# LSTM stage of a four-layer graph network: where the rounding of the next group's convolution stands among the steps of the current one

**Profile.** How to read it: one execution, slowest core, us unless ns; L and a number is a source line. 1 busy time by engine, 2 the same in 40 slices (tenths; PEclk the granted TensorE clock), 3 DMA queues, 4 the chain that set the end, 5 groups by cost and what they waited for, 6 DMA issues and landing times. The chain is left out here.

```text
span 1153.6 us, 16500 instructions
## 1 busy us (share of the span) xinstructions
PE 1049.9 (91%) x5405; PEld 873.3 (76%) x5405; DVE 842.3 (73%) x2098; ACT 592.4 (51%) x1158; POOL 84.7 (7%) x98
## 2 busy tenths in 40 slices
PE   5899999999999999996799888989998998999896
PEld 5777878777877777785688536868987996898685
DVE  6745767677776776767988677568877887686877
ACT  2333535253525344433445674576677668563854
POOL 0002020201102020202000001100010010000000
PEclk9999999999999999998799998999999999999988
DMA  7000000000000000000020100000010010001001
GB/s 192 10 1 1 1 0 0 0 0 0 0 0 0 0 0 0 1 0 1 1 64 0 11 0 1 1 0 1 1 38 1 1 38 1 1 1 37 1 1 37
DMA packets 27556, 12.74 MB, mean 11 GB/s; under 512 B 7152, under 2 KB 26480, under 8 KB 27504
## 3 DMA queue, kind: packets, MB, share of 16 engines
q1 hardware_dynamic: 27504, 12.09, 4.1%
HBM read 7.89 MB, written 4.19 MB: 10 GB/s over the span
## 5 line engine op out<-in xcount | busy, mean ns | idle before, releaser
L872 DVE TENSOR_TENSOR Y<-bank_a,Y 128x512 f32<-128x512 f32 x48 | 33.1, 689 | 87.9 <-PE bank_a L44 87.9
L1593 ACT ACTIVATE Y<-bank_a,gate_bias 128x512 f32<-128x512 f32 (+2 forms) x156 | 76.2, 566 | 34.2 <-PE bank_a L1730 33.9
L745 ACT ACTIVATE Y<-Y,neg_max 128x512 f32<-128x512 f32 x64 | 46.1, 721 | 79.2 <-DVE neg_max L913 77.1
L1593 ACT ACTIVATE Y<-bank_b,gate_bias 128x512 f32<-128x512 f32 (+2 forms) x156 | 76.0, 566 | 13.5 <-PE bank_b L1730 12.9
L1599 ACT ACTIVATE Y<-s_c 128x512 f32<-128x512 f32 (+2 forms) x88 | 45.5, 517 | 61.7 <-DVE s_c L1864 44.9
L169 POOL TENSOR_TENSOR ln_rstd<-ln_var,pow_half 128x8 f32<-128x8 f32 (+1 forms) x24 | 39.4, 1642 | 505.2 <-DVE ln_var L163 505.2
L177 ACT ACTIVATE Y<-X,ln_shift,ln_rstd 128x128 f32 (+1 forms) x128 | 51.0, 481 | 34.9 <-POOL ln_shift L171 34.9
L576 PE MATMUL bank_b<-ident,Y 128*128 128x128 f32 x320 | 48.0, 288 | 15.4 <-DVE Y L933 8.3
L576 PE MATMUL bank_a<-ident,Y 128*128 128x128 f32 x384 | 54.5, 278 | 5.6 <-ACT Y L177 2.5
L42 PE MATMUL bank_a<-x_t_hi,R_hi 128*128 128x512 f32 x144 | 57.1, 397 | 0.0
L44 PE MATMUL bank_a<-x_t_hi,R_lo 128*128 128x512 f32 x144 | 57.0, 396 | 0.0
(11 more groups left out here) (420 smaller groups left out, 3241.4 us busy)
## 6 DMA issues: line engine op xcount, KB each, us to landing
X<-in_x_dram SPq DMA_DIRECT2D x16, 256.0 KB, 4.0
out_dram<-X SPq DMA_DIRECT2D x16, 256.0 KB, 2.6
adj_rows<-in_adj_dram SPq DMA_DIRECT2D x1, 1024.0 KB, 6.0
Y<-in_L_gnn_Whh_dram SPq DMA_DIRECT2D x1, 768.0 KB, 8.1
w_raw<-in_L_gnn_W_dram SPq DMA_DIRECT2D x2, 128.0 KB, 2.2
wg_raw<-in_L_gnn_Wg_dram SPq DMA_DIRECT2D x2, 64.0 KB, 2.1
bg_raw<-in_L_gnn_bg_dram SPq DMA_DIRECT2D x2, 64.0 KB, 2.8
w_raw<-in_L_gnn_w_dram SPq DMA_DIRECT2D x1, 64.0 KB, 5.2
```

The lines of the kernel that those rows point to most:

```text
L745: act.activation(probs[:, nt, :], scores[:, nt, :], ACT.Exp, bias=neg_max[:, b, nt:nt + 1], scale=-1.0, accum_out=row_sum[:, b, nt:nt + 1] ...
L1593: act.activation(dst, src, ACT.Tanh if g == CELL else ACT.Sigmoid, bias=gate_bias[:, p - 1, g:g + 1]).then_inc(s.gates_read, 1)
```

**Starting point.**

- time, median of 3 runs: 1152.77 us
- the profiled execution: its own time, its span: 1155.55 us, 1153.6 us
- mean granted TensorE clock: 0.972 of full speed
- PE busy: 1049.9 us (91%)
- DVE busy: 842.3 us (73%)
- ACT busy: 592.4 us (51%)
- chain that ended last: PE 25%, DVE 10%, ACT 4% of the span

**Reference program.**

```python
h = maximum(layernorm(x), 0)
h = relu(einsum('ts,bsh->bth', adj, h @ Wg0 + bg0))      # graph convolution 0
h = relu(einsum('ts,bsh->bth', adj, h @ Wg1 + bg1))      # graph convolution 1
for p in range(1, 5):                                     # windows of 1, 2, 3, 4 nodes
    nw = 512 // p
    wins = h[:, :nw * p].reshape(16 * nw, p, 128)
    last = lstm_last(Wih[p-1], Whh[p-1], bih[p-1], bhh[p-1], wins)
    h = h.at[:, arange(nw) * p + p - 1].set(last)         # last node of each window
x = x + h

# one LSTM step; gates i, f, g, o
g = x_t @ Wih.T + h @ Whh.T + bias
c = sigmoid(f) * c + sigmoid(i) * tanh(g)
h = sigmoid(o) * tanh(c)
```

**Change tried.** Three places, all in the last stage.

1. ACT: `agg` (rounding of the filled bank) is issued right behind the unit's gates and tanh, ahead of `copy_evens`. The `hi` copies of even nodes of both streams now stand together behind stream 1's unit 2; stream 0's stood ahead of stream 1's unit 2 until now.
2. DVE: `agg` (the remainder) is issued inside `lstm_h`, ahead of the other stream's `lstm_cell` and of the remainder of `h`; it stood behind both.
3. PE: in the four units that wait for `drained`, the forget gate's input product comes after that of the output gate.

```diff
@@ scalar engine, turn
                     for s, n in ORDER:
                         lstm_step(s, u, n)
-                        if n == 2:
-                            copy_evens(s, u, hi_of)
+                        if ahead and (s.number, n) in FILL:
+                            agg(s, u + 1, AGG_0, 0, (FILL[s.number, n],))
+                        if n == 2 and s is s1:
+                            copy_evens(s0, u, hi_of)
+                            copy_evens(s1, u, hi_of)
                         if n == 3:
                             copy_evens(s, u, lo_of)
-                        if ahead and (s.number, n) in FILL:
-                            agg(s, u + 1, AGG_0, 0, (FILL[s.number, n],))
@@ tensor engine, lstm_step
-                    for g in gates_of(t):
+                    held = ahead and (s.number, n - 1) in FILL
+                    for g in sorted(gates_of(t), key=lambda g: held and g == FORGET):
...
-                        if ahead and g == FORGET and (s.number, n - 1) in FILL:
+                        if held and g == FORGET:
                             pe.wait_ge(s.drained, 4 * (u + 1) + FILL[s.number, n - 1] + 1)
@@ vector engine, lstm_h
-                def lstm_h(s, u, n, between=None):
+                def lstm_h(s, u, n, between=None, piece=None):
...
                     dve.tensor_tensor(tc, tc, o, ALU.mult).then_inc(s.has_h, 1)
+                    if piece is not None:
+                        agg(s, u + 1, AGG_0, 0, (piece,))
                     if between:
                         lstm_cell(between[0], u, between[1])
@@ vector engine, turn
-                        lstm_h(s, u, n, early)
-                        if ahead and (s.number, n) in FILL:
-                            agg(s, u + 1, AGG_0, 0, (FILL[s.number, n],))
+                        lstm_h(s, u, n, early, FILL.get((s.number, n)) if ahead else None)
```

**Estimate beforehand.** The prediction took TensorE to bound the LSTM stage: 13.8 us from waits for the filled bank's remainder plus 3 us of clock, summed as 17 us, gave 1136.5 us, range 1132 to 1144, with 0.94 on faster by over 0.2%.

**Outcome.** Faster: a run takes 1.5% less time than it did.

The kernel after took 1136.34 us (median of 4 runs, 1134.73 to 1137.46) beside 1152.98 us for the kernel before (4 runs, 1152.21 to 1154.73): a ratio of 0.9853, 95% interval 0.9834 to 0.9871, or 16.6 us less. The two profiled executions have spans of 1132.9 us and 1153.6 us, so these traces lie 20.7 us apart, some 4 us more than the medians: the one before took 1155.55 us itself, longer than the four runs of its median, and the one after was the shortest of its four.

The account below looks back on a forecast made before the run.

Parts of the forecast that it names:

- The step that the waits for the remainder, 15.2 us in six, are on the path that sets the end: TensorE's forget product waits for the filled bank's remainder, two waits in each of three groups; all savings shorten TensorE's path.
- The step that 0.4 us of the long wait stays and the short wait goes: Per group, TensorE's 3.50 us wait for the remainder shrinks to some 0.4 us; its 1.52 us wait vanishes.
- The term of 13.8 us for the waits: In three groups with fills, 3.1 us gained from the long wait and 1.5 us from the short: 3 x 4.6 us.
- The term of 3 us for the clock: Behind the long wait the lowered clock cost about 1.6 us; counted for two groups of three, 3 us more gained.
- The step that both streams' copies, one after the other ahead of stream 0's gates of unit 3, are covered by the fill behind: On ScalarE, copies of 1.19 us each start those gates about a microsecond after TensorE has them ready, covered by the fill.
- The rival, new waits of over 6 us in each group: Ahead of the units of three, doubled copies and later remainders of h eat the gain: 1155 us; no separate chance given.
- the gain of the long wait: 3.1 us of 3.50 us: rounding takes the copy's place, and the remainder directly follows VectorE's product.

**Why the prediction was right.**

The main cause: TensorE's forget product waited for VectorE's remainder of the filled bank, and VectorE held that remainder behind a cell product which itself waited for the other stream's gates (and behind the remainder of `h`, 0.6 us more; no run parts these two). With VectorE's part of the change alone, all else as before, the stretch with the three groups, measured from TensorE's first h product of the first group to that of the last, fell by 16.16 us. The whole change took it from 313.73 us to 294.95 us, 18.78 us less. With VectorE's part alone the kernel took 1136.38 us where the kernel before took 1155.73 us on the same chip.

- The step that the waits for the remainder, 15.2 us in six, are on the path that sets the end: right. They fell to 0.9 us, and no other wait of TensorE in these groups took their place.
- The step that 0.4 us of the long wait stays and the short wait goes: right. 0.37, 0.25 and 0.26 us stay of 3.59, 3.50 and 3.50 us, and nothing of the 1.52 us. The prediction credited the short wait to an earlier remainder and TensorE's new order together; with TensorE's order undone no short wait came back, so the remainder's place alone removes it.
- The term of 13.8 us for the waits, 4.6 us in each of three groups: too low by 1.9 us. The traces give 15.7 us: per group 3.23 us for the long wait, 1.76 us for the short one and 0.24 us for a wait of 0.25 us, of stream 1, that the sum left out. The short wait cost more than its 1.52 us, since the records of matmuls overlap. Here (344 columns) one starts 0.16 us after another and is listed with 0.32 us, so without the wait the forget product would have started 0.16 us ahead of its predecessor's end, where the listed idle time begins; and the matmul behind it started 0.08 us late.
- The term of 3 us for the clock, a fall behind two long waits of three: right for the two profiled executions. Twelve filler matmuls in each long wait of the kernel before, with the useful work waiting as long, kept the clock full and took 3.12 us off the stretch. But the medians lie 16.6 us apart, which leaves 0.9 us beside the 15.7 us of waits. How often the clock falls there in the runs without a trace is not shown, and outside the stretch the traces differ by up to 3.6 us.
- The step that both streams' copies, one after the other ahead of stream 0's gates of unit 3, are covered by the fill behind: right. ScalarE took those gates as soon as it was through with the copies, and TensorE did not wait for them. With stream 0's copy back in its old place, behind its rounding, the stretch changed by 0.08 us.
- The rival, new waits of over 6 us in each group from the copies and from remainders of `h` that come later: did not come. In the third group the later remainder of `h` ended at 965.88 us and TensorE took it at 966.91 us.
- The prediction laid the gain of the long wait to the rounding and to the remainder together. The runs part them. ScalarE's part alone (rounding ahead of the copies) took 1.0 us off each long wait, and the stretch was 4.63 us shorter, of which 1.6 us is clock. TensorE's alone (forget gate last) took 0.7 us off each and part of the shorter waits, 4.14 us in all. VectorE's alone took off 2.36 us and the whole short wait. Where VectorE's and ScalarE's are in place, TensorE's is still worth 2.08 us. Where VectorE's is in place and TensorE's is not, ScalarE's is worth 0.54 us (the stretch is 297.57 us without it and 297.03 us with it): the rounding alone ended only 0.1 us behind VectorE's own product, so the remainder could hardly start earlier.

The mechanism was right, but that the total came within 0.2 us, 1136.5 us predicted and 1136.34 us measured, is luck. The waits were worth 1.9 us more than forecast, and the rest of the time moves by more than that: on another chip the same change with stream 0's copy left in its old place, which has the same waits, was 20.5 us faster than the kernel before (1135.24 us beside 1155.73 us).

**What to carry to other kernels.**

When an engine that works in order holds a short operation that the busiest engine waits for, put it ahead of the first operation that itself waits for another engine. Look at what that engine does between the moment when the awaited operation's inputs are ready and its start, and not only at who feeds it: here those were 2.4 us, and no operation became faster. Parts of one reordering don't add: the three here were worth 16.2, 4.6 and 4.1 us of the stretch alone and 18.8 us together, clock included, so each is to be judged with the others in place. And where TensorE idles for some microseconds, look at the clock behind the wait: here it cost up to 1.6 us on top of a wait of 3.5 us.

**What the runs showed of the hardware.**

- The same wait need not bring the same clock. Behind idle times of 3.59, 3.50 and 3.50 us in one execution the clock fell in the first and third case and stayed full in the second; with the waits at 2.91, 2.80 and 2.81 us it fell in two of three, at 2.56, 2.48 and 2.48 us in one of three, and at 1.23 us and less in none of twelve. Behind the nine short waits of 1.52 us it did not fall either. One fall cost about 1.5 us: matmuls of 512 columns started 0.43 us apart in place of 0.23 us.
- The Trainium skill, in "TensorE: Matmul & The Clock Gate", section "HAM oscillation — how this bites in real kernels", tells of the same for waits on transfers: TensorE waits for its data, is throttled, and starts the next work cold. The traces agree for waits on another engine, by the granted clock of 0.64 and 0.57 over the 4 us behind two of the waits.
- The same kernel before took 1152.98, 1155.73 and 1154.51 us in three sets of runs (medians), while the stretch of some 300 us in the profiles followed the sum of the waits, with the clock's falls counted at 1.54 us each, to within 0.2 us in all eight traces. What moved the rest is in part the clock as well: behind the stretch, in the group without fills and the output, the eight traces took 75.2 to 75.9 us with two falls and 77.2 to 78.8 us with three. For effects of 1 to 3 us the stretch was the better measure, with one trace of each kernel behind it.
